# A graph layer and a mixture of experts in one kernel: buffers moved behind the weights, the router shifted by a piece, splits reordered

## The diff under test

Both `xTc` pairs and both `gT` pairs are now placed at higher addresses than `W`; job 0 alone reads its x from a pair of its own (`xT0_h`, `xT0_l`) at lower ones. `sil` and `g` move to where `gT` was, and the small routing tables to where `xT0` is after job 0. On ScalarE and VectorE the splits of pieces 8 to 12 stand between the norms of the same pieces, and no longer behind all of them; GpSimd begins with the graph weights only after piece 11. The router's parts on VectorE come one piece later (parts 4 and 5 with the next chunk's first piece), and the split of job 0's x three pieces sooner. Of the last block's second and third thirds GpSimd makes only the high parts, without waiting for the last unit's products; all nine low parts are on VectorE, four in job 23 and five in job 24. The load of weights for overflow blocks goes to the unused half of `W`.

```diff
--- before.py
+++ after.py
@@ -68,6 +68,7 @@
 WHOLE = tuple(range(8))
 SPLIT_STEP = {u: PIECES - 2 + max(u, 2 * u - 1) - max(0, u - 1) for u in WHOLE}
 AT_ONCE = 3
+LAST_BITES_AT = {0: (4, 5), 1: (6, 7), 2: (8,)}
 WARM = 3
 TURN = 3
 GATHER = 8
@@ -185,7 +186,8 @@
         x_all = sb("x_all", TILES * D)
         xT_all = sb("xT_all", DC * NP)
         place[0] = -(-place[0] // 2048) * 2048
-        xTc_h, xTc_l = [sb("xTc_h0", DC * WIDE, F32R), None], [sb("xTc_l0", DC * WIDE, F32R), None]
+        xT0_at = place[0]
+        xT0_h, xT0_l = sb("xT0_h", DC * WIDE, F32R), sb("xT0_l", DC * WIDE, F32R)
         zx_at = place[0]
         zx_h, zx_l = sb("zx_h", DC * WIDE, F32R), sb("zx_l", DC * WIDE, F32R)
         tables_at = place[0]
@@ -250,8 +252,8 @@
 
 
         place[0] = zx_at
-        gT_h = [sb(f"gT_h{b}", WIDE, F32R) for b in range(2)]
-        gT_l = [sb(f"gT_l{b}", WIDE, F32R) for b in range(2)]
+        sil = [sb(f"sil{b}", WIDE) for b in range(2)]
+        g = [sb(f"g{b}", WIDE) for b in range(2)]
         assert place[0] <= tables_at
         place[0] = late
         rows_in = [sb(f"rows_in{b}", 4 * D) for b in range(2)]
@@ -264,13 +266,22 @@
         assert place[0] <= region - 2 * WCOLS * 4
         place[0] = region + 2 * WCOLS * 4
         raw_w = sb("raw_w", WCOLS)
-        sil = [sb(f"sil{b}", WIDE) for b in range(2)]
-        g = [sb(f"g{b}", WIDE) for b in range(2)]
-        xTc_h[1], xTc_l[1] = sb("xTc_h1", DC * WIDE, F32R), sb("xTc_l1", DC * WIDE, F32R)
-        shared_here = place[0]
+
+        xTc_h, xTc_l = ([sb(f"xTc_{part}{b}", DC * WIDE, F32R) for b in range(2)] for part in "hl")
+        gT_h = [sb(f"gT_h{b}", WIDE, F32R) for b in range(2)]
+        gT_l = [sb(f"gT_l{b}", WIDE, F32R) for b in range(2)]
+        zx6_at = place[0]
         y_ring[1] = sb("y_ring1", 4 * D)
-        place[0] = shared_here
+        place[0] = zx6_at
         zx6_h, zx6_l = sb("zx6_h", DC * 3 * P, F32R), sb("zx6_l", DC * 3 * P, F32R)
+        assert place[0] <= nc.sbuf_usable_end, (place[0], nc.sbuf_usable_end)
+
+
+        raw_over = nc.alloc_sbuf_tensor_at("raw_over", [P, WCOLS], F32, offset=region - 2 * WCOLS * 4 + (EXTRA % 2 * 2 + 1) * WCOLS * 4)
+
+
+        place[0] = xT0_at
+        w_last = sb("w_last", D)
         pos_e = sb("pos_e", TILES * E)
         tmp1 = sb("tmp1", TILES * E)
         tmp2 = sb("tmp2", TILES * E)
@@ -292,8 +303,7 @@
         e_of = sb("e_of", OVER, parts=1)
         over_e = sb("over_e", OVER, I32, parts=1)
         more_i = sb("more_i", 1, I32, parts=1)
-        w_last = sb("w_last", D)
-        assert place[0] <= nc.sbuf_usable_end, (place[0], nc.sbuf_usable_end)
+        assert place[0] <= zx_at, (place[0], zx_at)
         bank = [ctx.enter_context(nc.psum_tensor(f"bank{b}", [P, 512], F32)) for b in range(8)]
 
         eps = small[:, 0:1]
@@ -453,6 +464,10 @@
 
         def gnn_bank(q, j):
             return bank[6 + j // 2] if q == LAST else bank[4 + j // 2]
+
+        def rows_split(i):
+
+            return (xT0_h, xT0_l) if i == 0 else (xTc_h[i % 2], xTc_l[i % 2])
 
         def turn_to(q, c):
 
@@ -593,8 +608,7 @@
 
 
             with sp.If(more > 1):
-                sp.wait_ge(s_weights_low, SUBS * BLOCKS - SUB)
-                sp.wait_ge(s_third_low, SUB)
+                sp.wait_ge(s_chunk_down, HALF_2 * HC)
                 sp.wait_ge(s_unit_turned, UNITS)
                 sp.wait_ge(s_y_emptied, 16 * 3)
                 with sp.Fori(1, OVER) as s:
@@ -603,7 +617,8 @@
                         sp.dma_start(xt[0][:, 0:D], sorted_dram[bass.ds(s * P + SURE * P, P), :]).then_inc(s_over_rows_in, 16)
                         for part in range(3):
                             at, cols = part * THIRD, THIRD
-                            sp.dma_start(raw_w[:, at:at + cols], weights[bass.ds(expert * P + P, P), at:at + cols]
+
+                            sp.dma_start(raw_over[:, at:at + cols], weights[bass.ds(expert * P + P, P), at:at + cols]
                                          ).then_inc(s_over_weights_in, 16)
                         own_wait(sp, s_over_y_taken, s)
                         sp.dma_start(y_dram[bass.ds(s * P + SURE * P, P), :], y_ring[0][:, 0:D]).then_inc(s_over_y_out, 16)
@@ -626,6 +641,7 @@
 
         @block.gpsimd
         def _(pool):
+            pool.wait_ge(s_piece, PIECES - 2)
             pool.wait_ge(s_w_gnn_in, 16)
             gate_raw = w_gnn_raw[:, DC * D:].rearrange("p (c e) -> p c e", c=DC)
             gate = gate_hl[:, :].rearrange("p (c h e) -> p c h e", c=DC, h=2)
@@ -672,11 +688,19 @@
             def split_expert(n):
 
                 into = half_of(n)
-                for part in range(1 if n == BLOCKS - 1 else 0, 3):
+                for part in range(3):
                     pool.wait_ge(s_weights_in[part], 16 * n)
                     for bite in range(3 * part, 3 * part + 3):
                         at, low_at = bite_at(bite)
-                        split(into[:, at], into[:, low_at], raw_w[:, at], SUBS * n + bite + 1 - (SUB if n == BLOCKS - 1 else 0))
+                        split(into[:, at], into[:, low_at], raw_w[:, at], SUBS * n + bite + 1)
+
+            def high_parts(n):
+
+                for part in range(1, 3):
+                    pool.wait_ge(s_weights_in[part], 16 * n)
+                    for bite in range(SUB * part, SUB * part + SUB):
+                        at, _ = bite_at(bite)
+                        pool.tensor_scalar(half_of(n)[:, at], raw_w[:, at], 1.0, 1.0, ALU.mult, ALU.mult).then_inc(s_rest_high, 1)
 
 
             pool.wait_ge(s_chunk_down, HC)
@@ -695,9 +719,9 @@
             for b in range(2, BLOCKS):
                 pool.wait_ge(s_chunk_down, jobs_before(b - 1) * HC)
                 if b == BLOCKS - 1:
-
-                    pool.wait_ge(s_chunk_product_low, HALF_2 * HC)
-                split_expert(b)
+                    high_parts(b)
+                else:
+                    split_expert(b)
                 if b in Y_EMPTY_AT:
                     first, end = (SURE + 1 + (OVER - 1) * (Y_EMPTY_AT.index(b) + j) // 3 for j in (0, 1))
                     pool.dma_start(y_dram[first * P:end * P, :].rearrange("(t p) d -> p t d", p=P),
@@ -711,10 +735,10 @@
                     with pool.If(more > s):
                         own_wait(pool, s_over_weights_in, s * 48)
                         into = half_of(EXTRA)
-                        pool.tensor_scalar(into[:, 0:WCOLS], raw_w[:, :], 1.0, 1.0, ALU.mult, ALU.mult
+                        pool.tensor_scalar(into[:, 0:WCOLS], raw_over[:, :], 1.0, 1.0, ALU.mult, ALU.mult
                                            ).then_inc(s_over_weights_high, 1)
                         own_wait(pool, s_over_weights_high, s)
-                        pool.tensor_tensor(into[:, WCOLS:], raw_w[:, :], into[:, 0:WCOLS].bitcast(F32), ALU.subtract
+                        pool.tensor_tensor(into[:, WCOLS:], raw_over[:, :], into[:, 0:WCOLS].bitcast(F32), ALU.subtract
                                            ).then_inc(s_over_weights_low, 1)
                         own_wait(pool, s_over_y_out, s * 16)
 
@@ -756,7 +780,8 @@
 
                 cols = PAIR * tiles_in(k // PIECES) * P
                 act.wait_ge(s_adj_in[k % RAW], 16 * (k // RAW + 1))
-                at_least(act, s_piece, k - HIGH + 1)
+
+                at_least(act, s_piece, 1 if k - HIGH in WHOLE else k - HIGH + 1)
                 act.activation(adj_h[k % HIGH][:, 0:cols], adj_raw[k % RAW][:, 0:cols], ACT.Copy).then_inc(s_adj_high, 1)
 
             def high_z(q):
@@ -791,18 +816,18 @@
 
             def high_x(i):
 
-                b, w = i % 2, tiles(i) * P
+                w, high = tiles(i) * P, rows_split(i)[0]
                 at_least(act, s_chunk_up, (i - 1) * HC)
                 if routed(i):
                     act.wait_ge(s_unit_turned, i - ROUTED + 1)
-                    act.activation(by_c(xTc_h[b], w), xT_unit[:, 0:DC * w].rearrange("p (c w) -> p c w", c=DC), ACT.Copy
+                    act.activation(by_c(high, w), xT_unit[:, 0:DC * w].rearrange("p (c w) -> p c w", c=DC), ACT.Copy
                                    ).then_inc(s_chunk_high, DC)
                     return
                 q = i if i < ROUTED else i - HALF_2
                 act.wait_ge(s_xT_kept, DC * (q + 1))
                 if i == 1:
                     act.wait_ge(s_logit_parts, LAST)
-                act.activation(by_c(xTc_h[b], w), by_c(xT_all, w, FIRST[q] * P), ACT.Copy).then_inc(s_chunk_high, DC)
+                act.activation(by_c(high, w), by_c(xT_all, w, FIRST[q] * P), ACT.Copy).then_inc(s_chunk_high, DC)
 
             act.wait_ge(s_eps, 1)
             act.activation(small[:, 1:2], eps, ACT.Sqrt)
@@ -810,10 +835,10 @@
                 for v in deviations_at(u):
                     deviation(v)
                 norm(u)
-            for u in range(len(WHOLE), PIECES):
-                for v in rows_split_at(u):
-                    high_xn(v)
-                high_adj(u)
```

(59 more changed lines are left out.)

## The computation

```python
# x: 3327 x 256, adj: 3327 x 3327, all float32
x = x + (adj @ (layernorm(x) @ gnn_weight) + bias)
xf = layernorm(x)
scores = softmax(xf @ gate_w.T)                  # 8 experts
topk_w, topk_i = top_k(scores, 2)
y = 0
for i in range(8):                               # hidden size 768
    y += comb[:, i:i+1] * ((silu(xf @ w1[i].T) * (xf @ w3[i].T)) @ w2[i].T)
shared = (silu(xf @ sw1.T) * (xf @ sw3.T)) @ sw2.T   # hidden size 1536
x = x + y + shared
```

## The kernel as it stood

| what | value |
|---|---|
| time, median of 3 runs | 975.33 us (975.09 to 975.95) |
| profiled execution: its time / its span | 976.16 us / 974.2 us |
| PE (TensorE matmul) busy | 964.7 us, 99% |
| PEld (weight load, overlaps PE) busy | 842.8 us, 87% |
| DVE (VectorE) busy | 557.0 us, 57% |
| ACT (ScalarE) busy | 373.8 us, 38% |
| POOL (GpSimd) busy | 386.5 us, 40% |
| chain that ended last, share on PE | 94% |

### Profiler output for the unedited kernel

One profiled execution on the slowest core, in us unless ns is written; L12 is line 12 of the kernel. 1 busy time (PEld: TensorE's weight loads), 2 busy tenths in 40 slices (PEclk: granted clock), 3 DMA queues, 4 the chain that ended last, 5 costly groups with the idle time before them and its releaser, 6 DMA issues.

```text
span 974.2 us, 14017 instructions
## 1 busy us (share of the span) xinstructions
PE 964.7 (99%) x5067; PEld 842.8 (87%) x5067; DVE 557.0 (57%) x1049; ACT 373.8 (38%) x600; POOL 386.5 (40%) x408
## 2 busy tenths in 40 slices
PE   9999999999999999999999999999999999999998
PEld 5888788887998888898989898898989898888888
DVE  6867666676567654445555555555555555555555
ACT  6743443434353433333333333333333343333332
POOL 1124334343307167706171735436171608523330
PEclk9999999999999999999999999999999999999999
DMA  9687888878722144432434546464533421322221
GB/s 341 197 243 230 266 248 240 263 228 243 222 110 70 33 130 143 138 66 71 92 91 83 161 88 187 90 177 99 93 88 70 114 39 46 92 65 66 66 65 39
DMA packets 161206, 131.33 MB, mean 135 GB/s; under 512 B 125456, under 2 KB 135952, under 8 KB 161136
## 3 DMA queue, kind: packets, MB, share of 16 engines
q1 hardware_dynamic: 150720, 99.61, 39.4%
q0 software_dynamic: 10416, 30.81, 8.9%
HBM read 92.11 MB, written 38.27 MB: 134 GB/s over the span
## 4 chain that ended last, share of the span: by engine, by line
PE 94%; DVE 2%; POOL 2%; issue 1%; ACT 1%; DMA 0%; POOLq 0%; DVEq 0%; ACTq 0%
PE bank L1452 45%; PE bank L1359 21%; PE bank L1482 12%; PE bank L1491 11%; PE bank L1378 2%; PE bank L1352 2%; DVE adj_l L942 1%; POOL W L652 1%; PE bank L1394 1%; POOL gathered L728 1%; PE bank L1415 1%; DVE logit_hl L1022 1%; POOL W L650 0%; PE bank L1408 0%; PE bank L1407 0%
## 5 line engine op out<-in xcount | busy, mean ns | idle before, releaser
L1452 PE MATMUL bank<-xTc_h,W 128*128 128x512 f32 (+2 forms) x1488 | 453.8, 367 | 0.0
L1452 PEld LDWEIGHTS bank<-xTc_h,W 128*128 128x128 f32 x1488 | 275.3, 188 | 34.6
L1452 PE MATMUL bank<-xTc_l,W 128*128 128x512 f32 (+2 forms) x744 | 273.2, 367 | 0.0
L1224 DVE TENSOR_TENSOR g<-bank,sil 128x512 f32<-128x512 f32 (+2 forms) x186 | 116.2, 625 | 223.4 <-ACT sil L850 223.4
L850 ACT ACTIVATE sil<-bank 128x512 f32<-128x512 f32 (+2 forms) x186 | 101.7, 547 | 314.0 <-PE bank L1452 313.9
L1359 PE MATMUL bank<-adj_h,xn_hl 128*128 128x512 f32 (+1 forms) x664 | 202.2, 380 | 2.2 <-DVE adj_l L942 2.1
L1237 DVE TENSOR_TENSOR gT_l<-g,gT_h 128x512 fp32r<-128x512 f32 (+2 forms) x185 | 132.2, 715 | 92.2 <-ACT gT_h L856 92.2
L650 POOL TENSOR_SCALAR W<-raw_w 128x512 fp32r<-128x512 f32 x87 | 65.8, 756 | 249.2 <-PE bank L1482 163.0
L856 ACT ACTIVATE gT_h<-g 128x512 fp32r<-128x512 f32 (+2 forms) x185 | 107.8, 583 | 136.2 <-DVE g L1224 130.0
L1452 PEld LDWEIGHTS bank<-xTc_l,W 128*128 128x128 f32 x744 | 139.7, 188 | 16.2
L1359 PEld LDWEIGHTS bank<-adj_h,xn_hl 128*128 128x128 f32 x664 | 123.7, 188 | 25.8 <-DVE adj_l L942 5.2
(11 more groups left out here) (123 smaller groups left out, 801.0 us busy)
## 6 DMA issues: line engine op xcount, KB each, us to landing
adj_raw<-adj_in SPq DMA_DIRECT2D x65, 512.0 KB, 4.3
raw_w<-experts_in SPq DMA_DIRECT2D x30, 768.0 KB, 4.5
adj_raw<-adj_in SPq DMA_DIRECT2D x26, 384.0 KB, 4.4
sorted_dram<-zrow POOLq DMA_DIRECT2D x54, 128.0 KB, 4.2
sorted_dram<-zrow POOLq DMA_DIRECT2D x20, 256.0 KB, 4.7
xt<-sorted_dram SPq DMA_DIRECT2D x64, 64.0 KB, 2.4
y_dram<-y_ring SPq DMA_DIRECT2D x64, 64.0 KB, 2.0
xt<-sorted_dram SPq DMA_DIRECT2D x64, 48.0 KB, 4.3
```

What stands on the lines that cost most here:

```text
L1224: dve.tensor_tensor(g[b][:, 0:n * P], bank[2 * b + 1][:, 0:n * P], sil[b][:, 0:n * P], ALU.mult).then_inc(s_chunk_product, 1)
L1452: mm = pe.matmul(dst[:, 0:n * P], w, moving, start=(k == 0), stop=(k == 3 * DC - 1))
```

## On the chip

New time over old: 0.9932, so faster.

The changed kernel takes 969.18 us (median of 4 runs, 968.19 to 969.77) where the kernel before took 975.64 us beside it: a ratio of 0.9932, with an interval of 0.9919 to 0.9944. That is 6.5 us faster.

The account below looks back on a forecast made before the run. TensorE was taken to bound the kernel, busy 964.7 of 974.2 us. Start and router 1.7, gathers 1.7, even shared jobs 0.4 and routed units 1.2 sum to 5.0 us: about 970.4 us, range 968.6 to 972.9.

Parts of the forecast that it names:

- one reason: Matmul rate: x and gT lying ahead of the weights or behind them sets the spacing; 0.4 plus 1.2 us.
- two terms: Matmul spacing in shared jobs and units, 0.4 plus 1.2 us; router's adj_l waits, within 1.7 us shared with the start.
- the start: First split pieces: splitting between the norms shortens TensorE's adj_l wait, longest 1.1 us; 1.7 us together with the router.
- The estimate: Matmul rate: 0.1 us for each of four even shared jobs, 0.4 us; routed units of four tiles, 1.2 us.
- The counterweight: Shared jobs: gT is loaded and W moves, so gT behind W reverses their order in some 900 matmuls; 3.6 us.
- its bad case: Shared jobs: reversed order costs 4 ns each, start and gathers return only 1.6; 975.7 us, no change; within 0.2%: 0.12.
- The router: Graph chunks: router one piece later on VectorE removes two adj_l waits of TensorE; within 1.7 us shared with the start.
- The last block: After the last unit: subtractions and wait taken off GpSimd start the gathers some 9 us sooner; 1.7 us.
- Its doubt: At the start: ScalarE's total work stays the same and it may now wait for adj loads; hence 1.7 us counted.

## Afterwards

### Why the prediction was right in its size, and wrong in one reason

The forecast was 970.4 us, in a range of 968.6 to 972.9; the time is 969.18, 6.5 us under the kernel before instead of 5.0. The direction and the view that only idle time and the spacing of the matmuls could shorten the run were right; one reason was wrong, two terms were too small and one, the start, was too large. With one part of the change put back at a time, the medians rose by 3.2 us (placement), 2.4 (router) and 1.3 (last block), about 7 in sum against 6.5 in all; figures from traces below are of single executions.

**The main cause: in-step starts, about 3.2 us.** The largest part of the gain comes from where x and `gT` begin within 512 bytes. With them placed as before and all else as changed, the kernel took 972.42 us. Before, `W` and the odd x pair began 224 bytes past a multiple of 512 bytes, `gT` and the even x pair on a multiple, and these two's matmuls of 512 columns came about 233 ns apart; the change happened to put all at 224 (called in step here), and in the units they come 226.7 ns apart. The prediction put it down to x and `gT` lying ahead of the weights or behind them. That step failed: with half of the weights moved above x and `gT` the kernel took 969.05 us, as fast as before that move; behind the weights on multiples of 2048 bytes it took 976.66 us, and 192 bytes out of step 975.22; ahead of the weights but in step it took 969.02, and behind them 512 bytes higher 968.71. Order and height do not matter; the place within 512 bytes does. Since `W` lay at 224 in every run, that it must be the weights' own place, and not 224 by itself, is inferred and not shown.

**Its size was off for the same reason.** The estimate gave 0.1 us to each of four even shared jobs and 0.15 us to each unit of four tiles, 1.6 us in all. In the traces even shared jobs gained 0.18, odd ones 0.08 and units of four tiles 0.15 to 0.24 us. Odd shared jobs and the units of four tiles had x in step before; but `gT`, between their products with x, was not, and behind each product with `gT` the first five matmuls (in odd shared jobs the first nine) came up to 236 ns apart; in the changed kernel it is none within the units and five in the shared jobs. The row of such a product (2.75 us for twelve, 229 ns each) already held that remainder, so it was a poor measure of the good rate, 226.7.

**The counterweight was seen, and is small.** In shared jobs `gT` is the loaded operand and the weights the moving one, with 256 columns. Twelve of these took 1.419 us out of step and 1.433 in step: 1.2 ns each, slower in step; the prediction, in its bad case, which held the reversed order to cost time, allowed 4 ns. Over 14 shared jobs that is about 1.1 us, and the 3.2 us are what is left after it.

**The router: 1.0 us counted, 2.2 measured; with job 0's split 2.7.** With the router's parts on VectorE one piece sooner, as before, the kernel took 971.58 us, and chunks 1 to 6 took 2.2 us longer than in the changed kernel; the 0.5 us left of these chunks' 2.7 is put down to the sooner split of job 0's x, which no run tested alone. The prediction took the listed waits of TensorE for `adj_l`, two of which were the router's, for the loss. The listed idle time was too small a measure. The timeline of the kernel before, in chunk 3:

```profile
151.12 1.32 DVE L1022 STREAM_TRANSPOSE logit_hl<-bank 32x128 f32<-32x128 f32 x4 [4.00 <-PE bank L1408]
...
152.59 1.22 DVE L942 TENSOR_TENSOR adj_l<-adj_raw,adj_h 128x1024 fp32r<-128x1024 f32 x1
...
153.41 0.94 PE L1359 MATMUL bank<-adj_h,xn_hl 128*128 128x512 f32 x2
...
153.86 0.19 PEld L1359 LDWEIGHTS bank<-adj_h,xn_hl 128*128 128x128 f32 x1 [0.48 <-DVE adj_l L942]
153.97 0.19 PEld L1359 LDWEIGHTS bank<-adj_l,xn_hl 128*128 128x128 f32 x1
```

Two matmuls in a row take 0.62 us where nothing waits, and 0.94 here: VectorE had stood idle 4.00 us until the logits came, and finished `adj_l`, which stands behind the router's part, only at 153.81 us. No idle time stands against PE, since one matmul is shown as 390 ns long while the next follows after 227, so a gap shorter than their difference vanishes, and a longer one is shown 0.16 us too short; the weight load's row shows it, 0.48 us idle. The matmul after it came another 0.11 us late, as its weights had not been loaded ahead. So chunks 3 and 4 lost 0.35 us each with no wait listed, and chunks 2 and 5 more than their idle time of 0.63 and 0.36 us.

**The last block: 1.7 us expected, 1.8 in the traces, 1.3 by the medians.** The chain before had shown the fifth gather landing near 828 us and VectorE doing its adds ahead of `gT_l`. With GpSimd's work and its wait put back, the kernel took 970.5 us and jobs 23 to 25 1.82 us longer, with the gathers on the chain again. In the changed kernel the first gather starts 16.8 us after the last unit begins, before it was 25.8: the 9 us foreseen. Here the term was about right and so was its reason.

**The start: about 0.7 us counted, no secure gain measured.** The forecast had 1.7 us for start and router together; less the router's 1.0 us of listed waits, 0.7 is the start's. Its doubt, that ScalarE may have to wait for loads of the adjacency there, was right: the first split piece began 1.3 us sooner, and the next pieces gave 1.0 back, since ScalarE had the same work behind a later load. That is a gain of 0.3 us in one trace; but in the ten traces with the same instructions there (the changed kernel and nine variants) the stretch up to chunk 1 took 36.80 to 38.81 us, in six of them more than the 37.30 of the one trace before. What the forecast left out is GpSimd: its work on the graph weights, put off to piece 11, falls on VectorE's last subtractions. The Trainium skill, in "SBUF — State Buffer", section "SBUF: two separate sides", states that among engines only VectorE and GpSimd contend, for a shared pair of ports that one of them holds for a whole instruction. The trace agrees: VectorE's two subtractions took 1.71 us in sum beside GpSimd's copies and 0.69 each without. In the changed kernel with the last block split as before, the last `adj_l` took 1.96 us instead of 0.88 and the pieces ended 1.8 us later, with the same instructions at the start. How much of the spread is GpSimd's doing no run separates.

On the main cause the Trainium skill, in "TensorE: Matmul & The Clock Gate", section "Step-by-step: what each phase is for", says that "Loading the next tile's weights doesn't steal SBUF read bandwidth from the running matmul." By that the starts of the two operands would be of no matter. Here the loads run under the matmuls as it says, yet 512-column matmuls came 233.3 or 226.7 ns apart with where x and `gT` start alone; the measurement decides.

What stays open: why the common place helps, whether it follows `W` when `W` moves, and its finest step. Offsets of 192 and 288 bytes were slow, so sharing the place within 64 bytes is not enough; 128 and 256 were not tried.

### What to carry to other kernels

When every matmul of 512 columns is followed by a weight load, try a start of the moving buffers that agrees with the weights' start modulo 512 bytes, and read the result from the distance between the starts of neighbouring matmuls, not from their mean duration. A gain that comes with a move in memory has several properties at once (order, height, alignment, neighbours): vary them one by one, and both operands, before naming one. And do not take PE's idle time for all that waits cost it: compare the length of equal stages, and look at the weight loads' idle time.

### What the hardware showed that was not expected

- Matmuls of 512 fp32r columns, each with its own weight load: 226.7 ns apart in step, about 233.3 (232.6 to 233.8) at 192 or 288 bytes out of step. With 256 columns, where the weights `W` move and `gT` is loaded, it is the other way: 119.4 in step, 117.5 to 118.3 out of it, in means of twelve. With 384 columns 173.3 in step; out of step both 173.3 and up to 176.7 were seen, and within one run a unit of three tiles took 19.12 us where its like took 19.38.
- The spacing has a memory: in shared jobs, after the change from one product to the other, the first five matmuls keep another spacing (232, 237, 228, 233 and 230 ns in job 3 of the changed kernel) before 226.7 sets in.
